# A transformer block on Trainium2: where the residual is added, where W1 and W2 are kept, and how eight token rows reach all partitions

### What does this kernel compute?

```python
h = _layernorm(x) * (1 + ca) + sa
x = x + ga * _L0_attn_ref(h, ...)     # attention ends with: out @ w_out.T + residual (its normalised input)
h = _layernorm(x) * (1 + cb) + sb
x = x + gb * _L0_ffn_ref(h, ...)
...
def _L0_ffn_ref(x, W1, b1, W2, b2, scale):
    lt = x[:, 1:17, :]                # 16 tokens of the sequence
    even, odd = lt[:, ::2, :], lt[:, 1::2, :]
    m1 = (even[:, :4, :, None] * odd[:, :4, None, :]).reshape(Bx, Hx, Dx)
    m2 = (even[:, 4:, :, None] * odd[:, 4:, None, :]).reshape(Bx, Dx, Hx)
    h = einsum('bsd,hd->bsh', x, W1) + scale * einsum('bsd,bhd->bsh', x, m1) + b1
    h = gelu(h)
    return einsum('bsh,oh->bso', h, W2) + scale * einsum('bsh,boh->bso', h, m2) + b2
```

### What was edited?

The residual goes into the banks of the out projection: VectorE adds `hbuf`, multiplies by the gate and adds `xt`, three operations of 128x512 for each quarter in place of two and of `base`. `xt` and `hbuf` keep their own memory; W1, W2 and the high part of the hidden values lie over the operands of the even pairs, and the split parts of W1 over `Pt`. The loads of W1 and W2 wait for the first score unit of the last step instead of `base`. The even token rows are transposed back (`back`), copied to `rb`, stored to DRAM and read back as a broadcast to 128 partitions (`laid`), in two loads of four rows. The diagonal matrices and the four products with ones are gone. `column` of the first half moves one score unit up, and the tail lists are reordered: the out projection of quarter 2 stands ahead of the first `ffn1`, and that of quarter 3 between turn 1 and turn 2.

```diff
-    dve_item("base", 0) + dve_item("normalise") + [(21, "column", 0), (22, "inverse", 0)] + dve_item("base", 1) + \
+    dve_item("normalise") + [(20, "column", 0), (22, "inverse", 0)] + \
     [(23, "out", 0), (None, "norm", 0), (31, "turn", 0), (None, "spread", 0)]
...
-TAIL_PE = [("out part", 0), ("lora", 0), ("lora", 1), ("out part", 1), ("column", 1), ("ffn1", 0), ("inverse", 1), ("turn", 1),
-           ("lora", 2), ("lora", 3), ("out", 2), ("ffn1", 1), ("turn", 2), ("ffn2", 0), ("out", 3), ("ffn1", 2),
-           ("turn", 3), ("ffn2", 1), ("ffn1", 3), ("ffn2", 2), ("ffn2", 3), ("ffn2", 4)]
-TAIL_M = [("lora", 0), ("lora", 1), ("out", 1), ("column", 1), ("inverse", 1), ("lora", 2), ("lora", 3), ("out", 2),
-          ("ffn2", 0), ("out", 3)] + [("ffn2", n) for n in range(1, 5)]
-TAIL_DVE = [("h3_low", 0), ("lora", 0), ("lora", 1), ("w_low", 0), ("out", 1), ("statistics", 1), ("column", 1), ("w_low", 1),
-            ("shift", 1), ("inverse", 1), ("lora", 2), ("lora", 3), ("h3_low", 1), ("w_low", 2), ("w_low", 3), ("out", 2),
-            ("statistics", 2), ("hidden", 0), ("shift", 2), ("hidden", 1), ("hidden", 2), ("hidden", 3), ("h3_low", 2),
-            ("ffn2", 0), ("out", 3), ("statistics", 3), ("shift", 3), ("hidden", 4), ("hidden", 5), ("h3_low", 3),
-            ("ffn2", 1), ("hidden", 6), ("hidden", 7), ("ffn2", 2), ("ffn2", 3), ("ffn2", 4)]
-TAIL_ACT = [("w_high", 0), ("w_high", 1), ("gelu", 0), ("norm", 1), ("gelu", 1), ("turn", 1), ("w_high", 2), ("w_high", 3),
-            ("gelu", 2), ("norm", 2), ("gelu", 3), ("turn", 2), ("gelu", 4), ("norm", 3), ("gelu", 5), ("turn", 3),
-            ("gelu", 6), ("gelu", 7)]
+TAIL_PE = [("back", 0), ("out", 1), ("column", 1), ("inverse", 1), ("out", 2), ("ffn1", 0), ("turn", 1), ("out", 3),
+           ("turn", 2), ("ffn1", 1), ("ffn2", 0), ("turn", 3), ("ffn1", 2), ("ffn2", 1), ("ffn1", 3), ("ffn2", 2),
+           ("ffn2", 3), ("ffn2", 4)]
+TAIL_M = [("out", 1), ("column", 1), ("inverse", 1), ("out", 2), ("out", 3)] + [("ffn2", n) for n in range(5)]
+TAIL_DVE = [("h3_low", 0), ("out", 1), ("column", 1), ("lora", 0), ("inverse", 1), ("lora", 1), ("w_low", 0), ("w_low", 1),
+            ("statistics", 1), ("out", 2), ("shift", 1), ("statistics", 2), ("lora", 2), ("shift", 2), ("hidden", 0),
+            ("lora", 3), ("hidden", 1), ("h3_low", 1), ("w_low", 2), ("w_low", 3), ("h3_low", 2), ("out", 3),
+            ("statistics", 3), ("shift", 3), ("hidden", 2), ("hidden", 3), ("ffn2", 0), ("h3_low", 3),
+            ("hidden", 4), ("hidden", 5), ("ffn2", 1), ("hidden", 6), ("hidden", 7), ("ffn2", 2), ("ffn2", 3), ("ffn2", 4)]
+TAIL_ACT = [("back", 0), ("w_high", 0), ("w_high", 1), ("gelu", 0), ("norm", 1), ("gelu", 1), ("turn", 1), ("norm", 2),
+            ("w_high", 2), ("w_high", 3), ("turn", 2), ("gelu", 2), ("gelu", 3), ("norm", 3), ("turn", 3), ("gelu", 4),
+            ("gelu", 5), ("gelu", 6), ("gelu", 7)]
...
+    odd_d = nc.dram_tensor("odd_rows", [2 * LORA, D], f32, kind="Internal").ap()
...
-        xt, hbuf, w1_sb, w2_sb = shared(
-            [("xt", [P, NT, D], f32), ("hbuf", [P, NT, D], f32)],
-            [("w1_sb", [P, KD, HID], f32), ("w2_sb", [P, NH, D], f32)])
+        xt, hbuf = sb("xt", [P, NT, D]), sb("hbuf", [P, NT, D])
         hT, w2_h, w2_l, *odd_pair = shared([("hT", [P, KD, S], f32)], [(n, [P, NH, D], f32r) for n in ("w2_h", "w2_l")],
                                            operands(1))
-        w1_h, w1_l, *even_pair = shared([(n, [P, KD, HID], f32r) for n in ("w1_h", "w1_l")], operands(0))
+        w1_sb, w2_sb, hid_h, *even_pair = shared([("w1_sb", [P, KD, HID], f32), ("w2_sb", [P, NH, D], f32)],
+                                                 [("hid_h", [P, 2, NH, QT], f32r)], operands(0))
...
-        wd, silu_bc, ws, ws_h, ws_l, hid_h, Pt = shared(
+        wd, silu_bc, ws, ws_h, ws_l, w1_h, w1_l, Pt = shared(
             [("wd", [P, KD, 2, R], f32), ("silu_bc", [P, KD, P], f32),
              ("w_swap_sb", [P, 2, P], f32), ("w_swap_h", [P, 2, P], f32r), ("w_swap_l", [P, 2, P], f32r)],
-            [("hid_h", [P, 2, NH, QT], f32r)], [("Pt", [P, P_RING, HALF], f32)])
+            [(n, [P, KD, HID], f32r) for n in ("w1_h", "w1_l")], [("Pt", [P, P_RING, HALF], f32)])
...
-        D_sb, swapped = shared([("D_sb", [P, 2 * LORA, KD, P], f32)], [("swapped", [P, 2, S], f32)])
+        laid, swapped = shared([("laid", [P, 2 * LORA, D], f32)], [("swapped", [P, 2, S], f32)])
...
-                    sp.wait_ge(base_done, NHALF)
+                    sp.wait_ge(t_ready, T_AT["score", p, 0] + 1)
                     for n in W_PIECES:
                         load_w(n)
+                    sp.wait_ge(t_used, T_AT["back", 0, 0] + 1)
+                    sp.dma_start(odd_d, rb[0:2 * LORA, 0:D]).then_inc(odd_out, 16)
+                    sp.wait_ge(odd_out, 16)
+                    for second in range(2):
+                        rows = slice(LORA * second, LORA * (second + 1))
+                        sp.dma_start(laid[:, rows, :].rearrange("p r d -> p (r d)"),
+                                     odd_d[rows, :].rearrange("(a r) d -> a (r d)", a=1).partition_broadcast(P))\
+                            .then_inc(laid_in[second], 16)
...
-            def lora(n):
-
-                bank = m_bank("lora", NP - 1, n)
-                pe.wait_ge(spread_done, KD)
-                pe.matmul(bank[:, :], ones[:, :], D_sb[:, TPL * n:TPL * (n + 1), :, :],
-                          start=True, stop=True).then_inc(m_ready, 1)
+            def back():
+
+                bank = t_bank("back", 0, 0)
+                pe.wait_ge(t_used, T_AT["turn", 0, 0] + 1)
+                for k in range(KD):
+                    mm = pe.transpose(bank[0:2 * LORA, k * P:(k + 1) * P], h3T[:, k, 1:1 + 4 * LORA:2], ident[:, :])
+                mm.then_inc(t_ready, 1)
...
-                act.wait_ge(m_used, M_AT["lora", NP - 1, n] + 1)
+                act.wait_ge(add_done, ADDS * NP)
+                act.wait_ge(lora_done, n + 1)
...
+                if n in (0, 2):
+                    act.wait_ge(w_split, n + 2)
...
+                if what == "back":
+                    act.activation(rb[0:2 * LORA, 0:D], filled("back", 0, 0)[0:2 * LORA, 0:D], ACT.Copy).then_inc(t_used, 1)
...
+                dve.tensor_tensor(rows, rows, hbuf[:, TPQ * q:TPQ * (q + 1), :], ALU.add).then_inc(x1_done, 1)
+                dve.wait_ge(x1_done, 2 * q + 1)
                 dve.tensor_tensor(rows, rows, row(2, TPQ), ALU.mult).then_inc(x1_done, 1)
-                dve.wait_ge(x1_done, q + 1)
-                dve.wait_ge(base_done, NHALF)
-                dve.tensor_tensor(sl, rows, sl, ALU.add).then_inc(m_used, 1)
+                dve.wait_ge(x1_done, 2 * q + 2)
+                dve.tensor_tensor(sl, rows, xt[:, TPQ * q:TPQ * (q + 1), :], ALU.add).then_inc(m_used, 1)
...
-            def base(half):
-
-                tiles = slice(TPH * half, TPH * (half + 1))
-                dve.tensor_tensor(xres[:, tiles, :], hbuf[:, tiles, :], row(2, TPH), ALU.mult).then_inc(gated_h, 1)
-                dve.wait_ge(gated_h, half + 1)
-                dve.tensor_tensor(xres[:, tiles, :], xres[:, tiles, :], xt[:, tiles, :], ALU.add).then_inc(base_done, 1)
...
-                for k in range(KD):
-                    dve.tensor_tensor(D_sb[:, :, k, :],
-                                      ident[:, :].rearrange("p (a n) -> p a n", a=1)
-                                      .broadcast_to([P, 2 * LORA, P]),
-                                      h3T[:, k, 1:1 + 4 * LORA:2].rearrange("p (a n) -> p a n", n=1)
-                                      .broadcast_to([P, 2 * LORA, P]), ALU.mult).then_inc(spread_done, 1)
...
-                bank = filled("lora", NP - 1, n)
+                dve.wait_ge(laid_in[second], 16)
                 for a in range(TPL):
                     i = TPL * part + a
-                    even = bank[:, a * D:(a + 1) * D]
+                    even = laid[:, TPL * n + a, :]
...
-                last.then_inc(m_used, 1)
+                last.then_inc(lora_done, 1)
```

More of the change, by code:

```diff
@@ L209, in t_order @@
     for what, q in TAIL_PE:
-        units += [("turn", 0, q)] if what == "turn" else \
+        units += [(what, 0, q)] if what in ("turn", "back") else \
             [("ffn1", q, bank) for bank in range(NH // 2)] if what == "ffn1" else []
@@ L348, in build @@
             sem(n) for n in ("normed_x", "centred", "modulated", "shifted", "normed_h", "normed"))
-        gates_done, gated_h, base_done = sem("gates_done"), sem("gated_h"), sem("base_done")
+        gates_done = sem("gates_done")
         c_high, swap_split, pair_split, wv_split = (sem(n) for n in ("c_high", "swap_split", "pair_split", "wv_split"))
@@ L365, in build @@
         x1_done = sem("x1_done")
-        odd_done, spread_done = sem("odd_done"), sem("spread_done")
+        odd_done, odd_out, laid_in, lora_done = sem("odd_done"), sem("odd_out"), [sem(f"laid_in{n}") for n in range(2)], sem("lora_done")
         w_high = sem("w_high")
```

(12 more changed lines are left out.)

### What did one profiled run look like?

How to read it: one execution, slowest core, us unless ns; L and a number is a source line. 1 busy time by engine, 2 the same in 40 slices (tenths; PEclk the granted TensorE clock), 3 DMA queues, 4 the chain that set the end, 5 groups by cost and what they waited for, 6 DMA issues and landing times.

```text
span 484.1 us, 7805 instructions; the slowest of 8 cores (480.0 to 484.1 us)
## 1 busy us (share of the span) xinstructions
PE 462.2 (95%) x2816; PEld 281.3 (58%) x2816; DVE 352.8 (73%) x532; ACT 226.3 (47%) x446; POOL 332.0 (69%) x271
## 2 busy tenths in 40 slices
PE   6989999899999999999999999999999798999997
PEld 6756544544545445455454545545453474989997
DVE  2776878778888789788888878978659835676442
ACT  1353454544465544645436454464454223755560
POOL 1252358579889989989998998988999919202100
PEclk9999999999999999999999999999999799999999
DMA  6700020001200010120120001011012050000001
GB/s 187 232 1 1 26 84 2 1 1 46 56 2 39 15 48 0 46 56 2 45 56 1 29 21 43 0 46 44 3 62 71 1 173 2 0 2 15 8 23 45
DMA packets 13318, 18.59 MB, mean 38 GB/s; under 512 B 5728, under 2 KB 9312, under 8 KB 13024
## 3 DMA queue, kind: packets, MB, share of 16 engines
q1 hardware_dynamic: 12976, 18.02, 12.3%
q10 hardware_dynamic: 304, 0.07, 0.1%
HBM read 12.66 MB, written 1.11 MB: 28 GB/s over the span
## 4 chain that ended last, share of the span: by engine, by line
PE 75%; DVE 16%; issue 4%; DMA 3%; ACT 2%; POOL 0%; SPq 0%; DVEq 0%; ACTq 0%
PE O L782 19%; PE T L737 15%; PE M L548 8%; PE T L750 5%; DVE mxp L1206 5%; PE R L502 4%; PE T L622 4%; PE M L596 3%; PE T L531 3%; PE M L622 2%; PE R L622 2%; PE R L596 2%; DMA VS<-in_w_mod 2%; PE T L563 1%; DVE VS L1222 1%
## 5 line engine op out<-in xcount | busy, mean ns | idle before, releaser
L1082 POOL TENSOR_TENSOR acc<-acc,Pt 128x512 f32<-128x512 f32 x192 | 251.8, 1332 | 25.5 <-ACT Pt L942 14.3
L942 ACT ACTIVATE Pt<-T 128x512 f32<-128x512 f32 x256 | 135.7, 605 | 155.8 <-PE T L750 155.7
L1206 DVE TENSOR_REDUCE mxp<-M 128x2 f32<-128x1024 f32 x120 | 147.0, 1225 | 53.5 <-PE M L548 50.0
L782 PE MATMUL O<-Pt,Vp 128*64 128x512 f32 x512 | 126.7, 613 | 0.0
L782 PEld LDWEIGHTS O<-Pt,Vp 128*64 128x64 f32 x512 | 31.1, 137 | 61.1 <-issue 38.6
L548 PE MATMUL M<-k_high,q_high 64*128 64x512 f32 x250 | 58.8, 452 | 6.1 <-DVE mxp L1206 5.5
L548 PEld LDWEIGHTS M<-k_high,q_high 64*128 64x128 f32 x250 | 24.4, 183 | 63.2 <-DVE mxp L1206 32.7
L1082 POOL TENSOR_TENSOR acc<-Pt 128x512 f32<-128x512 f32 x32 | 42.5, 1350 | 15.4 <-ACT Pt L942 15.4
L1012 POOL TENSOR_TENSOR rstd<-ve,neg_half 128x4 f32<-128x4 f32 (+1 forms) x8 | 8.2, 1031 | 64.8 <-DVE ve L1120 64.8
L737 PE MATMUL T<-q_high,k_high 64*128 64x512 f32 x256 | 51.8, 399 | 0.7 <-ACT Pt L942 0.6
L737 PE MATMUL T<-q_high,k_low 64*128 64x512 f32 x256 | 50.8, 391 | 0.0
(11 more groups left out here) (202 smaller groups left out, 704.7 us busy)
## 6 DMA issues: line engine op xcount, KB each, us to landing
Vp<-VS SPq DMA_DIRECT2D x8, 512.0 KB, 3.0
rb<-inverse_sums SPq DMA_DIRECT2D x14, 256.0 KB, 3.8
w_sb<-in_w SPq DMA_DIRECT2D x8, 256.0 KB, 6.4
xt<-in_x SPq DMA_DIRECT2D x2, 512.0 KB, 9.8
wp<-in_w_pair SPq DMA_DIRECT2D x8, 128.0 KB, 3.8
cos_sin<-in_rope SPq DMA_DIRECT2D x1, 1024.0 KB, 10.4
VS<-in_w_mod SPq DMA_DIRECT2D x1, 1024.0 KB, 13.8
wo<-in_w_out SPq DMA_DIRECT2D x1, 1024.0 KB, 5.2
```

The lines of the kernel that those rows point to most:

```text
L782: mm = pe.matmul(OB[DH * h:DH * h + DH, :], Vp[u][:, k, DH * h:DH * h + DH], Pt[:, (2 * i + h) % P_RING, :], start=(k == 0), stop=(k == NT ...
L942: act.activation(Pt[:, j % P_RING, :], bank[:, :], ACT.Exp, scale=SCALE).then_inc(t_used, 1)
L1082: added = pool.tensor_tensor(sl, Pt[:, (j - 2 + h) % P_RING, :] if k == 1 else sl, Pt[:, (j + h) % P_RING, :], ALU.add)
L1206: dve.tensor_reduce(mxp[:, part, at:NT:TPH, m % 2], MM[:, :, :], AX.X, ALU.max).then_inc(m_used, 2)
```

### How long did it take before?

| what | value |
|---|---|
| three executions | 486.06, 501.59 and 516.0 us |
| profiled execution | 486.01 us; its slowest core spans 484.1 us, the others 480.0 to 483.8 us |
| mean granted TensorE clock of the cores | 0.989 to 0.996 |
| busy share of the span | PE 95%, DVE 73%, POOL 69%, ACT 47% |
| chain that ended last | PE 75%, DVE 16%, issue 4%, DMA 3%, ACT 2% |
| granted clock, 378 to 382, 382 to 386, 386 to 390 us | 0.72, 0.50, 0.93 |
| TensorE's waits, 385 to 484 us | 1.3 us on `D_sb`, 0.2 us on `n2buf` |
| one quarter of the out projection (32 products) | 6.91 us |
| `ffn1` or `ffn2` of one quarter (48 products) | 5.75 us |
| `rb<-inverse_sums`, a broadcast of 256 KB from DRAM | 3.8 us from issue to landing |
| `inverse_sums<-rc`, a store of 4 KB | 1.4 us from issue to landing |
| turn of quarter 0 ends on TensorE; ScalarE has taken it | 402.4 us; 404.4 us |
| first `w_sb<-M,sodd,w_sb` on VectorE | 410.6 us, 0.47 us each, 16 of them |

### What was expected?

TensorE was taken to bound the kernel where the change acts. Gains of 2.7 (stop), 2.5 (clock behind it) and 3.0 us (tail), about 8 us, led from 486.0 to 478 us; range 471 to 489 us.

### What happened to the run time?

Run time went down by 0.59%.

Ratio of the changed kernel to the kernel before: 0.9941, with a 95% interval of 0.992 to 0.9962. That is 2.9 us of 486.2 us, where 8 us were forecast. The undisturbed executions took 481.92, 483.39 and 483.81 us, those of before 485.41 to 486.98 us; the median of all executions, 496.73 us, contains some in which the cores of one die or of both ran at a lower clock, and all comparisons leave those out.

The account below looks back on a forecast made before the run.

Parts of the forecast that it names:

- The stop in the last attention step goes: Last attention step: TensorE's idle time until the column reciprocal, behind the first half's residual on VectorE, goes: 2.7 us.
- the low clock behind it goes too: Behind that stop, the granted clock of 0.50 slowed the inverse and eight value products; without the stop 2.5 us return.
- The tail gives 3.0 us: From turn 0 to the end: spreading products go, transposes back are added and waits change places; a gain of 3.0 us.
- four spreading products: Tail: these TensorE products go, 1.96 us for two, 0.86 us for each of the others, 3.7 us in all.
- the transposes back: Tail: these added transposes cost about 0.4 us.
- The waits: Tail: TensorE's 2.7 us without products become 1 us for ScalarE, 0.6 us column reciprocal, 1.4 us second-half inverse.
- The third VectorE operation hides under score units: The added third VectorE operation, 0.7 us, is hidden under score units and so costs no time.
- The strongest way to the other side: Store and broadcast land several microseconds late for VectorE's list; TensorE idles at the inverse, its clock falls: 490 us.

### Why was the prediction wrong?

The forecast was 478 us, 8 us less; the change took about 2.9 us off 486.2 us (ratio 0.9941). The main cause is the tail, the stretch from the transposes of row quarter 0 (turn 0) to the end: it was to give 3.0 us and gave 0.1 us, because TensorE's waits grew by 1.8 us in place of 0.3 us and its clock fell behind two of them, which cost 1.6 us and was not in the sum. A smaller part is missing in the last attention step, where the low clock stayed on five of eight cores.

- **The stop in the last attention step goes, 2.7 us: right.** TensorE stood idle behind the residual on VectorE for 2.7 us on six cores and 4.0 us on two, and no longer does on any. With only the residual moved out of the way in the kernel before, and the column sums one score unit earlier, the kernel took 4.2 us less (ratio 0.9913), as much as the whole change or more. The gain measured comes from here.
- **With the stop, the low clock behind it goes too, 2.5 us: wrong on five of eight cores.** The step took the idle time for the whole cause of the low clock. On these five cores the 16 products of the inverse still took 1.72 to 1.98 us in place of 1.09 us, with no wait ahead of them; between the slowest cores the stretch gave 3.4 us in place of 5.2 us. What is left as a cause are the 16 products of one column each, which the profile shows as 1.95 us of busy time: with four full-width products among them, in one profile, all eight cores kept the full clock.
- **The tail gives 3.0 us: wrong, and the main cause of the missing gain.** From turn 0 to the end a core took 82.36 us against 82.43 us. The four spreading products went (3.7 us) and the transposes back cost 0.38 us, as forecast. Two terms failed:
  - *The waits.* The forecast set 3.0 us of waits against 2.7 us "without products" in the kernel before. TensorE's idle time in this stretch was 1.5 us before and 3.3 us after. So the sum after was nearly right, though not its parts: 0.25 us in place of 1 us for ScalarE, 0.91 and 1.04 us around the second inverse (forecast 0.6 and 1.4 us), and 1.09 us ahead of turn 1, which was not forecast at all. The figure for before was 1.2 us too high, and so the sum took waits as already paid for that the kernel before did not have.
  - *The clock.* No term stood for it. In the kernel before a whole `ffn1` ran between the column sums and the inverse, without a wait; now TensorE waits on both sides of a short inverse. The granted clock fell to its level of 1.2 GHz behind that on every core, and the out projection of quarter 2 took 8.7 to 10.1 us in place of 7.1 us. With full-width products of ones in both waits it took 7.14 us and the tail 80.64 us: 1.7 us back, and the kernel as a whole at a ratio of 0.9862.
- **The wait of 1.1 us ahead of turn 1** came because ScalarE's table load stood behind the wait for the first `ffn1` bank. With ScalarE's new wait put behind its first GELU the load ran early and this wait was gone on every core, but the tail was no shorter (82.41 us): 1.1 us of waiting turned up ahead of the second `ffn1`, for VectorE's low part `h_l`. VectorE's list has the last additions to W2 ahead of it, and one of them now started inside an operation of GpSimd and took 1.56 us in place of 0.7 us. With the waits filled, the early table load and that low part moved ahead in VectorE's list, the tail took 79.41 us, 3.0 us under before, and the kernel had a ratio of 0.9831. The forecast figures are met there, but in part by luck: by other waits than those of the forecast, and with the low clock still there in the last attention step on six of eight cores.
- **The third VectorE operation hides under score units: right for quarter 0.** From its out projection to turn 0 it is 14.94 us in both kernels. In the tail there are no score units: there the third operation, 0.70 us, stands between the out projection of quarter 1 and the reciprocal that TensorE waits 0.91 us for.
- **The strongest way to the other side, late adapter rows: did not come.** The two loads landed 4.5 and 6.0 us after issue, and VectorE started its first addition without idle time.

In the six profiles of the change and of kernels made from it or with its last attention step, the same wait-free stretch behind the column sums has the low clock on 25 of 48 cores and the full one on 23. The Trainium skill, "TensorE: Matmul & The Clock Gate", section "What's actually happening", says that the number of slow products at a kernel's start is "run-variable", as it depends on the phase of the clock gate. The traces point the same way, for a fall of the clock late in a kernel. Behind the two waits in the tail of the changed kernel the loss was there on all eight cores, but of a size that varied, 1.6 to 3.0 us.

### What carries over to other kernels?

When work between two short waits of TensorE moves elsewhere, price the clock and not only the waits: two waits of about 1 us next to narrow products cost 1.6 to 3 us more on the products behind them, and full-width filler in the waits gave that back. Compare waits with waits: the idle time of the engine before, read from its trace, and not a span less the products counted in it. A wait removed is worth its length only if the next engine in the chain is early; follow the chain one step further before counting it, and ask what the earlier engine will now run beside. A wait added ahead of the first use of a new ScalarE function can push the table load behind another wait; put it behind that first use if the data allow.

### What did the runs show of the hardware?

- TensorE shown as busy can still lose its clock: 16 products of one column fill 1.95 us, and behind them, without any wait, the granted clock was 0.50 on some cores of an execution and 1.00 on others. This window, which begins 1.3 us behind them, is of the slowest core of the kernel in which the residual was moved alone:

```profile
378.00:380.00 2.00, 2.00 (x18) 1.75 (x18) 0.00 (x0) 1.08 (x2) 1.86 (x3) 0.50 0.00 0
```

- An addition to W2 on VectorE that read SBUF was slowed by GpSimd. In the six kernels that read the token rows from SBUF, 48 of the 768 additions to W1 and W2 started while GpSimd's 128x512 addition to `xres` was running, 0.1 to 0.4 us behind its start, and these 48 took 1.55 to 1.59 us; all the others took under 0.8 us. In the kernel before, where the rows were read from a bank of PSUM, 32 additions to W1 started inside the same operation and took 0.47 us, as the others did within 0.01 us. Two additions in a row share part of their time, so a group of four shows less than four times the length of one.
- Four additions to W2, of 128x256 with every fourth column read, took 1.66 us in the kernel before, from PSUM, and 2.45 us from SBUF where GpSimd was not in the way; four additions to W1, which read the rows in order, took 1.62 us from SBUF. The Trainium skill, "SBUF — State Buffer", section "Door 1: The DMA port swizzle (why `[64,N]` ≈ `[32,N]`)", says that SBUF has lines of 16 bytes and that each access that crosses to a new one pays a penalty, which is the case for every fourth float32. That agrees with 2.45 us against 1.62 us. The same passage counts a step of up to four float32 as free, and by that the two would be alike; the measurement decides. No run here changes the step alone, so the cause stays open.
